# A two-layer conditioned block with a mixture of experts: tokens regrouped by expert through DRAM

### What does this kernel compute?

```python
# first residual
ys = cond * 1/16
d = rsqrt(einsum('bi,io->bo', ys*ys, w*w) + 1e-8)
x = x + einsum('bsi,io->bso', x * ys[:, None, :], w) * d[:, None, :]
# second residual (x_flat: the 4096 tokens of the new x)
shared_out = (silu(x_flat @ sw1.T) * (x_flat @ sw3.T)) @ sw2.T            # 256 -> 512 -> 256
s = sigmoid(x_flat @ router_w.T + (cond @ router_t_w.T) per batch row)    # 8 scores
_, topk_idx = top_k(s + router_bias, 2)
s_sel = take_along_axis(s, topk_idx, axis=1)
denom = sum(s_sel, axis=1)
gates = where(denom > 1e-9, s_sel / (denom + 1e-9), 0.5)
combine = sum(gates[:, :, None] * one_hot(topk_idx, 8), axis=1)
H = gelu(einsum('nd,ehd->enh', x_flat, rw1))                              # exact gelu, 8 x 128
O = einsum('enh,edh->end', H, rw2)
routed_out = einsum('end,ne->nd', O, combine)
x = x + (shared_out + routed_out) / 3
```

### What does the change do?

The experts are no longer computed for every token. The kernel becomes three stretches on PE. First, for all 8 chunks: the first residual, the router, one unit of the shared expert per chunk, and a transposition of the new x to rows of tokens (`turn`); then 12 further units of the shared expert. Meanwhile DVE ranks the scores of half of the tokens (2048) at a time, counts the tokens of each expert with two matmuls, and turns the counts into a slot for each of a token's two choices (`places`; blocks of 256 slots, each owned by one expert, 23 blocks in each half, whatever the routing). POOL scatters the token rows by indirect DMA into the slots in DRAM (128 rows in one DMA, 64 DMAs in all). Second, 46 blocks: SP loads 256 rows, PE transposes them back, runs the owner's two layers on 256 columns, its number having been read from memory on PE and on DVE, and SP stores the result rows; DVE copies the owner's first-layer weights to a buffer for each block. POOL gathers each token's two result rows by indirect DMA (64 DMAs in all) and DVE mixes them with the gates; those of the first half come while the second half's blocks run, those of the second half after the last block is stored. Third, the last 12 units of the shared expert, with the mixed rows transposed back (`turn_back`) and added. The shared expert's silu is now one ACT.Silu instead of a sigmoid and a product.

The first-layer matmuls of the shared expert, its second layer and the first residual stay as before in number and shape; 4 PSUM banks for the first layer become 2, and the ring of the hidden layer goes from 4 to 3. The dropped lines are those of the functions shown above. The core of the diff:

```diff
+HALVES = 2
+HC = CH // HALVES
+HT = HC * TT
+BS = 256
+BT = BS // P
+HNB = HT * P * TOP_K // BS + E - 1
+NB = HALVES * HNB
+MAXB = HT * P // BS
+GA = 2 * SU
+GB = 3 * SU
+G_ALL = CH * SU
+XB = 4
+YB = 4
...
+        xg = [f32(t[:, c]).rearrange("p (s c) -> p s c", s=BT) for t in (xs_hi, xs_lo) for c in range(KC)]
+        xg_hi = [x2_hi[1][:, j].rearrange("p (c s) -> p c s", c=KC) for j in range(2)]
+        xg_lo = [x2_lo[1][:, j].rearrange("p (c s) -> p c s", c=KC) for j in range(2)]
+        we_now = [x2_hi[0][:, j].rearrange("p (a c h) -> p a c h", a=2, c=KC) for j in range(2)]
+        g_hi = [x2_lo[0][:, j, 0:BS] for j in range(2)]
+        g_lo = [x2_lo[0][:, j, BS:2 * BS] for j in range(2)]
+        y_sb = [hid[:, j].rearrange("p (s c) -> p s c", s=BT) for j in range(2)]
+        g_sb = [hid[:, 2, j * BS:(j + 1) * BS] for j in range(2)]
+        yg = [[w[:, c] for c in range(KC)] for w in (w0_sb, w0_sq, f32(w0_hi[:]), f32(w0_lo[:]))]
...
+        rows = [nc.dram_tensor(f"rows{h}", (HNB * BS, C), F32, kind="Internal").ap() for h in range(HALVES)]
+        y_rows = [nc.dram_tensor(f"y_rows{h}", (HNB * BS, C), F32, kind="Internal").ap() for h in range(HALVES)]
...
+            sp.wait_ge(blank_done, 1)
+            for h in range(HALVES):
+                sp.dma_start(rows[h].rearrange("(n p) c -> p n c", p=P),
+                             blank[:].unsqueeze(1).broadcast_to([P, HNB * BT, C])).then_inc(blanked, 16)
+            def load_rows(b):
+                h, at = divmod(b, HNB)
+                if at == 0:
+                    sp.wait_ge(scattered[h], 16 * TOP_K * HT)
+                if b == 0:
+                    sp.wait_ge(l0_done, KC * CH)
+                if b >= XB:
+                    sp.wait_ge(xg_mm, b - XB + 1)
+                sp.dma_start(xg[b % XB], rows[h][at * BS:(at + 1) * BS, :].rearrange("(s p) c -> p s c", s=BT)
+                             ).then_inc(xg_in[b % XB], 16)
+            def store_rows(b):
+                h, at = divmod(b, HNB)
+                sp.wait_ge(y_done, b + 1)
+                sp.dma_start(y_rows[h][at * BS:(at + 1) * BS, :].rearrange("(s p) c -> p s c", s=BT), y_sb[b % 2]
+                             ).then_inc(y_stored[2 * h + b % 2], 16)
+            for b in range(XB - 1):
+                load_rows(b)
+            for b in range(NB):
+                if b + XB - 1 < NB:
+                    load_rows(b + XB - 1)
+                store_rows(b)
...
+            def turn(k, j):
+                pe.wait_ge(x2_done, KC * k + KC)
+                n = 2 * k + j
+                if n == 0:
+                    pe.wait_ge(consts, 2)
+                else:
+                    pe.wait_ge(turned, n)
+                for i in range(2):
+                    toks = slice((2 * j + i) * P, (2 * j + i + 1) * P)
+                    for c in range(KC):
+                        mm = nc.tensor.transpose(turnA[:, i, cols[c]], x2[:, k, c, toks], ident[:])
+                mm.then_inc(turn_mm, 1)
...
+            def turn_rows(b):
+                pe.wait_ge(xg_in[b % XB], 16 * (b // XB + 1))
+                if b == 0:
+                    pe.wait_ge(turned, 2 * CH)
+                    pe.wait_ge(routed, HALVES)
+                if b >= 2:
+                    pe.wait_ge(xg_lo_done, b - 1)
+                for s in range(BT):
+                    for c in range(KC):
+                        mm = nc.tensor.transpose(xg_ps[b % 2][:, c, s * P:(s + 1) * P], xg[b % XB][:, s, cols[c]], ident[:])
+                mm.then_inc(xg_mm, 1)
+            def expert_first(b):
+                if b >= 2:
+                    pe.wait_ge(gelu_done, b - 1)
+                else:
+                    pe.wait_ge(hid_done, GB + 2 * SU)
+                pe.wait_ge(we_done, b + 1)
+                pe.wait_ge(xg_hi_done, b + 1)
+                w = we_now[b % 2]
                 for c in range(KC):
...
+                    high(h_ps[b % 2], w[:, 0, c, :], w[:, 1, c, :], xg_hi[b % 2][:, c, :], c == 0)
+                pe.wait_ge(xg_lo_done, b + 1)
                 for c in range(KC):
...
+                    mm = low(h_ps[b % 2], w[:, 0, c, :], xg_lo[b % 2][:, c, :], c == KC - 1)
+                mm.then_inc(h_mm, 1)
+            def expert_second(b, e):
+                if b == 0:
+                    for j in range(1, W2P):
+                        pe.wait_ge(w2_lo_done[j], 1)
+                if b >= 2:
+                    pe.wait_ge(y_done, b - 1)
+                hi = w2_hi[:, bass.ds(e + SU, 1), :].rearrange("p a c -> p (a c)")
+                lo = w2_lo[:, bass.ds(e + SU, 1), :].rearrange("p a c -> p (a c)")
+                pe.wait_ge(g_hi_done, b + 1)
+                pe.wait_ge(g_lo_done, b + 1)
+                for s in range(BT):
+                    slots = slice(s * P, (s + 1) * P)
+                    mmul(y_ps[b % 2][:, s, :], g_hi[b % 2][:, slots], hi, start=True, stop=False)
+                    mmul(y_ps[b % 2][:, s, :], g_hi[b % 2][:, slots], lo, start=False, stop=False)
+                    mm = mmul(y_ps[b % 2][:, s, :], g_lo[b % 2][:, slots], hi, start=False, stop=True)
+                mm.then_inc(y_mm, 1)
+            def owner_of(b):
+                h, at = divmod(b, HNB)
+                if at == 0:
+                    pe.wait_ge(routed, h + 1)
+                return pe.value_load(owner_i[h][0:1, at:at + 1], min_val=0, max_val=E - 1)
+            def turn_back(k):
+                pe.wait_ge(mixed_done, TT * (k + 1))
+                if k == 0:
+                    pe.wait_ge(y_done, NB)
+                if k > 0:
+                    pe.wait_ge(out_done, KC * k)
+                h, t = tile_at(TT * k)
+                for o in range(KC):
+                    for q in range(TT):
+                        mm = nc.tensor.transpose(x2_ps[o][:, q * P:(q + 1) * P], y_all[h][:, t + q, cols[o]], ident[:])
+                    mm.then_inc(back_mm, 1)
...
+            for k in range(CH):
+                first_layer(k)
+                if k == 0:
+                    pe.wait_ge(consts, 4)
+                    pe.wait_ge(tb_spread_done, 1)
+                    mmul(tb_ps, ones[0:B, :], tb_spread[:], start=True, stop=True).then_inc(tb_mm, 1)
+                turn(k, 0)
+                if k + 1 < CH:
+                    modulated(k + 1)
+                turn(k, 1)
+                if k == HC + 1:
+                    counts(0)
+                    pe.wait_ge(counted, 1)
+                router(k)
+                if k == 0:
+                    pe.wait_ge(tb_all_done, 1)
                 else:
...
+                    second_layer(k - 1)
+            for g in range(GA, GB + 2 * SU):
+                first_layer(g)
+                if g == GA:
+                    second_layer(g - 1)
+                elif g > GA + 1:
+                    second_layer(g - 2)
+                if g == GA + 3:
+                    counts(1)
+            second_layer(GB + 2 * SU - 2)
+            second_layer(GB + 2 * SU - 1)
+            turn_rows(0)
+            e_last = None
+            for b in range(NB):
+                e_now = owner_of(b)
+                if b + 1 < NB:
+                    turn_rows(b + 1)
+                expert_first(b)
+                if b > 0:
+                    expert_second(b - 1, e_last)
+                e_last = e_now
+            expert_second(NB - 1, e_last)
+            for g in range(GB + 2 * SU, G_ALL):
+                first_layer(g)
+                if g > GB + 2 * SU + 1:
+                    second_layer(g - 2)
+                if g in MIX_AT:
+                    turn_back(MIX_AT[g])
+            second_layer(G_ALL - 2)
+            second_layer(G_ALL - 1)
+            turn_back(CH - 1)
...
+            def rows_hi(b):
+                act.wait_ge(xg_mm, b + 1)
+                if b >= 2:
+                    act.wait_ge(h_mm, b - 1)
                 else:
...
+                    act.wait_ge(b_done, GB + SU)
+                A(xg_hi[b % 2], xg_ps[b % 2], ACT.Copy).then_inc(xg_hi_done, 1)
+            def expert_hidden(b):
+                act.wait_ge(h_mm, b + 1)
+                if b >= 2:
+                    act.wait_ge(g_lo_done, b - 1)
+                else:
+                    act.wait_ge(lo_done, GB + 2 * SU)
+                A(g_sb[b % 2], h_ps[b % 2], ACT.Gelu).then_inc(gelu_done, 1)
+                act.wait_ge(gelu_done, b + 1)
+                if b >= 2:
+                    act.wait_ge(y_mm, b - 1)
+                else:
+                    act.wait_ge(b_done, GB + 2 * SU)
+                A(g_hi[b % 2], g_sb[b % 2], ACT.Copy).then_inc(g_hi_done, 1)
+            def rows_out(b):
+                act.wait_ge(y_mm, b + 1)
+                if b >= 2:
+                    h, at = divmod(b - 2, HNB)
+                    first = HNB * h
+                    before = sum(1 for i in range(first, b - 1) if i % 2 == b % 2)
+                    act.wait_ge(y_stored[2 * h + b % 2], 16 * before)
```

(213 more changed lines are left out.)

963 lines of the change are left out of this document (446 added, 517 removed).

### Where does the old version spend its time?

How to read it: one execution, slowest core, us unless ns; L and a number is a source line. 1 busy time by engine, 2 the same in 40 slices (tenths; PEclk the granted TensorE clock), 3 DMA queues, 4 the chain that set the end, 5 groups by cost and what they waited for, 6 DMA issues and landing times.

```text
span 354.3 us, 4674 instructions
## 1 busy us (share of the span) xinstructions
PE 349.1 (99%) x1601; PEld 278.6 (79%) x1601; DVE 193.7 (55%) x418; ACT 163.7 (46%) x286; POOL 143.1 (40%) x108
## 2 busy tenths in 40 slices
PE   8999999999999999999999999999999999999996
PEld 8688788788887888878887788878888788888884
DVE  5796397664455645556455572655625665243223
ACT  4864566344614546154371454615444245515331
POOL 1596554235512444125531344413553144513541
PEclk9999999999999999999999999999999999999999
DMA  7806117103410043100431013310311103301001
GB/s 254 329 1 228 71 33 266 61 0 121 145 62 32 4 154 142 59 0 24 156 118 59 0 68 112 118 59 0 116 64 59 59 0 120 110 10 62 0 0 60
DMA packets 9453, 29.55 MB, mean 83 GB/s; under 512 B 1376, under 2 KB 2016, under 8 KB 9440
## 3 DMA queue, kind: packets, MB, share of 16 engines
q1 hardware_dynamic: 9152, 29.23, 22.8%
q10 hardware_dynamic: 288, 0.16, 0.1%
HBM read 25.07 MB, written 4.33 MB: 83 GB/s over the span
## 4 chain that ended last, share of the span: by engine, by line
PE 96%; DMA 1%; DVE 1%; ACT 0%; SPq 0%; issue 0%; DVEq 0%; ACTq 0%
PE first_ps L249 17%; PE first_ps L250 17%; PE first_ps L254 17%; PE out_ps L249 13%; PE out_ps L254 13%; PE out_ps L250 13%; PE x_ps L250 2%; PE x_ps L254 2%; PE x_ps L249 2%; PE x_ps L311 1%; DMA x_sb<-in_x_dram 1%; ACT xs_hi L440 0%; DVE x L583 0%; DVE xs_lo L561 0%; ACT x_hi L454 0%
## 5 line engine op out<-in xcount | busy, mean ns | idle before, releaser
L796 POOL TENSOR_TENSOR hid_lo<-hid,hid_hi 128x512 fp32r<-128x512 f32 x95 | 127.9, 1349 | 193.0 <-ACT hid_hi L485 193.0
L249 PE MATMUL first_ps<-x_hi,w_hi 128*128 128x512 f32 x256 | 101.7, 397 | 0.8 <-ACT x_hi L454 0.8
L250 PE MATMUL first_ps<-x_hi,w_lo 128*128 128x512 f32 x256 | 101.1, 395 | 0.0
L254 PE MATMUL first_ps<-x_lo,w_hi 128*128 128x512 f32 x256 | 98.5, 395 | 0.0
L674 DVE TENSOR_TENSOR hid<-nonlin,comb_b 128x512 f32<-128x512 f32 x64 | 45.1, 709 | 87.4 <-ACT nonlin L477 72.6
L477 ACT ACTIVATE nonlin<-first_ps 128x512 f32<-128x512 f32 x64 | 38.1, 597 | 89.9 <-PE first_ps L254 89.9
L249 PE MATMUL out_ps<-hid_hi,w_hi 128*128 128x512 f32 x192 | 76.4, 398 | 0.0
L250 PE MATMUL out_ps<-hid_hi,w_lo 128*128 128x512 f32 x192 | 75.9, 395 | 0.0
L254 PE MATMUL out_ps<-hid_lo,w_hi 128*128 128x512 f32 x192 | 75.8, 395 | 0.0
L485 ACT ACTIVATE hid_hi<-hid 128x512 fp32r<-128x512 f32 x96 | 59.9, 624 | 13.2 <-DVE hid L674 13.0
L249 PEld LDWEIGHTS first_ps<-x_hi,w_hi 128*128 128x128 f32 x256 | 48.0, 188 | 13.3 <-issue 1.4
(11 more groups left out here) (82 smaller groups left out, 216.6 us busy)
## 6 DMA issues: line engine op xcount, KB each, us to landing
comb_b<-comb_rows SPq DMA_DIRECT2D x32, 512.0 KB, 3.8
x_sb<-in_x_dram SPq DMA_DIRECT2D x7, 512.0 KB, 4.9
out_dram<-out_sb SPq DMA_DIRECT2D x7, 512.0 KB, 2.6
w_sb<-in_w_dram SPq DMA_DIRECT2D x6, 512.0 KB, 9.9
w_sb<-in_w_dram SPq DMA_DIRECT2D x3, 256.0 KB, 5.1
x_sb<-in_x_dram SPq DMA_DIRECT2D x2, 256.0 KB, 3.7
comb_rows<-combT SPq DMA_DIRECT2D x32, 4.0 KB
out_dram<-out_sb SPq DMA_DIRECT2D x1, 256.0 KB, 2.0
```

What stands on the lines that cost most here:

```text
L249: nc.tensor.matmul(out_ap, hi_l, hi_r, start=start, stop=False)
L250: nc.tensor.matmul(out_ap, lo_l, hi_r, start=False, stop=False)
L254: return nc.tensor.matmul(out_ap, hi_l, lo_r, start=False, stop=stop)
L796: G.tensor_tensor(hid_lo[:, r, :], hid[:, r, :], f32(hid_hi[:, r, :]), ALU.subtract).then_inc(lo_done[r], 1)
```

### How long did it take before?

| | before |
|---|---|
| time, median of 3 runs | 356.29 us (355.55 to 356.31) |
| the profiled execution's own time / its span | 356.06 us / 354.3 us |
| PE busy | 349.1 us (99%), 1601 matmuls |
| PEld busy | 278.6 us (79%) |
| DVE busy | 193.7 us (55%) |
| ACT busy | 163.7 us (46%) |
| POOL busy | 143.1 us (40%) |
| granted TensorE clock, mean | 1.0 |
| DMA moved | 29.55 MB, mean 83 GB/s |

### Did it help?

The edit cost 8.1% of the run time.

The kernel after takes 385.11 us (median; 382.1 to 387.1) against 356.3 us before: 1.0807 times as long, interval 1.0733 to 1.088. The forecast was 321 us, and faster.

The account below looks back on a forecast made before the run. The prediction took TensorE, busy 99% of the span, to bound the kernel before, and no engine to lead clearly in the new blocks. Its terms, 157 + 13 + 5 + 115 + 4 + 16 + 8 + 4 = 322 us, gave 321 us, range 297 to 349.

Parts of the forecast that it names:

- What bounds the kernel before, and what is removed: Whole kernel: TensorE bounds it, busy 99%; 768 routed-expert matmuls go, 672 at 0.234 us stay, 157 us.
- A block of 256 slots at 2.5 us: The 46 blocks: no engine leads clearly, stages lag by one block; 115 us, with 4 us to fill and drain.
- The strongest way to the other side: Blocks: owner's number read on PE and DVE plus row loads make 3.3 us each, 152 us, total 359; slower 0.10.
- The first stretch, with 8 us of waits: Ahead of the blocks: PE waits for DVE's residual with one set of buffers, perhaps 8 us.
- Scatters and gathers at 1.5 us each beside other work: 128 indirect DMAs lie beside shared-expert work if each costs POOL about 1.5 us; last gathers and stores add 4 us.
- The sum: Whole kernel: all terms added, 157 + 13 + 5 + 115 + 4 + 16 + 8 + 4 = 322 us.
- The transpositions outside the blocks, put at 0.13 us each: Outside the blocks: 128 transpositions of 128x128 at about 0.13 us each, 16 us, estimated from a few shorter matmuls.

### Why was the prediction wrong?

- **What bounds the kernel before, and what is removed.** TensorE's matmuls on 512 columns start every 0.234 us and fill 99% of the time before; 768 of 1440 of them go, 180 us. This held: what remains of them starts every 0.23 us where the granted clock is 1.0, and the last stretch (12 shared units, transpositions, stores) took 66 us against 65 in the sum.
- **A block of 256 slots at 2.5 us: this step failed.** The prediction added up the engines' work for a block (ACT 2.2 us, DVE 2.3 us, PE 2 us) and put 2.5 us for 46 blocks, 119 us with filling. The work was about that size (1.8 us on ACT and 1.9 us on PE in a traced block), but it doesn't set the period, which was 3.35 us, 156 us in all. The load of a block's rows is queued on SP behind the store of the result of four blocks before, and lands 2.9 us (median) after its issue. Transposition, two layers, result, store, load, next transposition is a loop over only two blocks, 5.9 us where it was traced, and PE waited 48 us in it. The sum had no term for this wait. With each load queued one block earlier, ahead of that store, and nothing else changed, the blocks took 112.6 us (2.38 us each) and the kernel 342.4 us, 13.6 us below the kernel before in the same rounds. **This order of SP's queue is the main cause of the slowdown: 42.7 us, more than the 29 us by which the kernel got slower.** Of the 44 us that the blocks lost by it, 33 are waits of PE, and 11 are matmuls that took longer at a granted clock of 0.92 instead of 1.00. With SP left to the loads and the stores issued by ScalarE instead, the waits for loads were gone too and the time was 347.1 us; ScalarE's own order then makes most of the 2.47 us a block.
- **The strongest way to the other side** was named as reading the owner's number on PE and DVE together with the row loads, 3.3 us a block and 359 us. The period was met, the cause only by half: with a constant in place of the number the kernel took 383.8 us, the same as with it. All of it was the loads. Its 359 us were too low since the first stretch was long as well.
- **The first stretch, with 8 us of waits: this term was too small, and the stretch 24 us longer than summed up.** The prediction gave DVE's arithmetic for the routing (ranks, counts, slots) no place in DVE's order. In the trace PE waits 23.6 us between 11 us and the blocks, nearly all of it for DVE: 5.4 us for a low half behind two rounds of ranks, 3.1 us for the counts behind the gates, then 1 to 3 us each time, most of them behind the second half's routing. The granted clock fell to 0.50 from 66 to 70 us, right after the 5.4 us in which PE did nothing, and 512-column matmuls started every 0.43 us there instead of every 0.23. They did so for some 14 us ahead of the blocks, which costs about 7 us, an estimate from these rows; with the 15.6 us of waits beyond the 8 it makes most of the 24. With the ranks of two quarters made twice, 7.5 us in DVE's order, the kernel took 11.3 us more, so DVE had no slack there: PE waited 6 us more and its matmuls took 7 us longer at a lower clock. Spreading the routing of the first half over one more chunk won only 6.9 us (378.3 us), as a wait of 5.0 us came up 20 us later, behind the assignment of slots.
- **Scatters and gathers at 1.5 us each beside other work:** this held. The 64 scatters took 1.0 us of POOL and 0.3 us between two, from 94 to 178 us; the second half's first block came after them, and PE never waited for a scatter or a gather directly.
- **The sum.** By stretch the prediction's terms make 320 us; its 322 us have the matmuls of the first residual, 3 us, twice. 320 us + 37 us (blocks) + 24 us (first stretch) + 1 us is 382 us, against a span of 382.9 us. The transpositions outside the blocks, put at 0.13 us each, started every 0.09 us (four in 0.36 us, from 50.30 to 50.66 us), 5 us less in all than the 16 us in the sum. The 37 us of the blocks alone were enough to leave the range, which ended at 349 us; both together made the kernel slower than before by 8%.

### What carries over to other kernels?

When data makes a round trip through DRAM in a software pipeline, cost the loop and not the engines: from the event that lets a load be issued, through its queue and its landing, to the work that leads to that event again, divided by the number of blocks the loop spans. Here the load queued behind a store took over the store's wait for a result. Put such a load ahead, or on a queue of its own, and see whose order that lengthens. And routing arithmetic on an engine that also feeds the matmuls has to be placed in that engine's order instruction by instruction: a run of two rounds of ranks made PE wait 5.4 us, though DVE was busy only 64% of the span. The time lost was more than the waits, as the granted clock was lower after them.

### What did the runs show of the hardware?

- A 256 KB load of rows from DRAM landed 2.9 us after its issue (median) with the DMA engines busy 56 to 66% of the time in the blocks, 3.7 us after it at 81% and 4.0 us after it at 80 to 86%:

```profile
161.00:240.00 79.00, 52.95 (x380) 47.78 (x379) 38.94 (x76) 46.56 (x97) 13.54 (x14) 0.96 0.56 172
240.00:317.00 77.00, 53.18 (x355) 48.78 (x353) 42.74 (x90) 42.49 (x90) 30.76 (x32) 0.89 0.66 199
```
```profile
161.00:214.00 53.00, 46.54 (x364) 42.77 (x363) 35.99 (x72) 44.07 (x93) 13.86 (x14) 1.00 0.80 247
214.00:273.00 59.00, 48.44 (x371) 43.94 (x371) 43.17 (x94) 43.56 (x93) 30.99 (x32) 1.00 0.86 267
```

  The first two rows are windows of the kernel after, the last two of the one with the load ahead of the store: length, busy us of PE, PEld, DVE, ACT and POOL, granted clock, DMA share, GB/s. The 81% are those of the kernel whose stores ScalarE issues. There a store landed after 3.7 us instead of 2.2, and ScalarE waited 6.2 us for that in the blocks.
- Where PE waited longer, its matmuls were slower too. In the blocks of the kernel after, with 48 us of waits for rows, PE was busy 106.7 us at a mean granted clock of 0.92; the same matmuls took 95.6 us at 1.00 where it waited 15 us. A shorter wait won a third more than its own length.
- Moving a store to another issuing engine won 38 us here. The Trainium skill, page "DMA: Bandwidth & Descriptors", section "Issuing engines are not separate DMA queues", says that initiating DMAs on several engines only saves the sequencer's time to initiate them, "which is usually small relative to the DMA itself". The loads were indeed not faster (3.7 us to landing in that run against 2.9). What was saved is SyncE's wait for a result, ahead of a load that didn't need it.
- Reading a number from memory into DVE's registers shows as 0.31 us of idle time before the instruction that uses it; with a constant instead the gap is gone. An indirect DMA of 128 rows of 1 KB shows as 0.96 us of POOL.
